# Gated graph network, one core: r's two halves ahead of the candidate's product on TensorE, r ahead of a cast on ScalarE

## Chip, cores and metric

One core of one Trainium2 chip. The metric is the device time of one execution in microseconds (us), the median of the runs shown. The kernel takes the whole problem in one launch.

## What is computed

64 graphs of 128 nodes with 128 channels pass through five layers of a gated graph network (message, aggregation over the adjacency matrix, GRU cell); then comes a residual sum and a layer norm. Cut to what matters:

```python
A = (adj != 0)
h = x
for l in range(5):
    m = h @ weight[l]
    agg = einsum('bij,bid->bjd', A, m)
    gi, gh = agg @ w_ih.T + b_ih, h @ w_hh.T + b_hh
    r = sigmoid(i_r + h_r)
    z = sigmoid(i_z + h_z)
    n = tanh(i_n + r * h_n)
    h = (1 - z) * n + z * h
out = layernorm(x + h * mask)
```

## The kernel before

**Tiles and steps.** Four graphs side by side make a tile of 128x512 (channels by 4 x 128 nodes); 16 tiles times 5 layers are 80 steps, worked off one per slot. Five tiles are in flight in turn, so that a step's own predecessor lies five slots back. Every state `hT` and every aggregate is split into a high and a low fp16 part, and each product is three matmuls of 512 columns (`three_pass`: high x high, high x low, low x high; lines 315 to 317). The message weight is folded into the gate weights ahead of the loop (`u_hi`, `u_lo`), so that a slot has only products with the state's parts `h_parts` (weights `whh`) and with the aggregate's parts `g_hi`, `g_lo` (weights `u`).

**A slot on TensorE** (`slot(s)`, PE in the profile), in program order: P_r from the state (called r-state below), P_hn from the state (the candidate's product), P_r from the aggregate (r-aggregate, which closes P_r), the aggregation of the next step into P_agg (lines 327 and 329, eight matmuls of 128 columns), P_z from the state, P_in from the aggregate, P_z from the aggregate. Now and then something follows: a turn of finished states for the output (`turn`), a spread of peaks, a fold of weights.

**The other engines' slot s**, each in its own program order, bound to one another by semaphores only:

- ScalarE (ACT): `z_gate(s-1)` (line 425), `n_gate(s-1)` (439), `state_high(s+3)` (455, the fp16 cast of a state for three slots later), `r_gate(s)` (434), `aggregate_high(s+1)` (446, g_hi), then now and then `scaled_start` (459) or `unscale` (471).
- VectorE (DVE): `minus_change(s-1)` (527), a first group of extras, `reset_hidden(s)` (542, tile `t_sb`), `aggregate_low(s+1)` (553, g_lo), `candidate(s)` (548), `new_state(s-1)` (534), a second group of extras. The extras are few per slot: `adjacency` (558), `largest`, `peaks_of`, `exponents`, `sigmas`, `row_stats` (610), and in slots 51 to 54, 59, 61, 63 and 65 to 69 the short dependent operations of the norm chain (`norm_stage`, lines 621 to 645).
- GpSimd (POOL): `keep_part(s-1)` (778, tile `e_sb`), `state_low(s+3)` (783, the low part of the cast state), then now and then `residual` (800) and `normalize` (806).
- SyncE (SP) issues in order: the transpose of `h_parts(s+3)` into `h_nodes`, loads of later tiles, stores of finished ones.

**Waits that matter here.** The first P_hn matmul waits for t_sb of the slot before (`s_t`, its bank is read by line 542). The first r-aggregate matmul waits for g_lo of its own step (`s_glo`), which VectorE writes right after t_sb of the slot before. `n_gate(s-1)` waits for `candidate(s-1)`, `reset_hidden(s)` for r and P_hn, `aggregate_high(s+1)` for the aggregation, `aggregate_low(s+1)` for g_hi.

Of the kernel before, what the change touches and what calls it, by code (L numbers as in the profile page):

```python
# [29 lines left out]
def gated_graph_layers(  # L30
# [24 lines left out]
    GR, GZ, GN = 0, 1, 2  # L55
# [23 lines left out]
    def done(step):  # L79

        return step + 1
# [54 lines left out]
    with ctx:  # L136
        def sb(name, shape, dt=fp32):
            return ctx.enter_context(nc.sbuf_tensor(name, shape, dt))

        def ps(name):  # L140
            return ctx.enter_context(nc.psum_tensor(name, [128, W], fp32))
# [10 lines left out]
        whh_hi = sb("whh_hi", [128, GATES * C], fp16)  # L152
        whh_lo = sb("whh_lo", [128, GATES * C], fp16)
# [48 lines left out]
        P_hn, P_r, P_z, P_T = ps("P_hn"), ps("P_r"), ps("P_z"), ps("P_T")  # L202
# [15 lines left out]
        s_hn, s_r, s_in, s_z, s_agg = sem("s_hn"), sem("s_r"), sem("s_in"), sem("s_z"), sem("s_agg")  # L218
        s_rsig, s_zsig, s_ntanh, s_ghi, s_hhi = sem("s_rsig"), sem("s_zsig"), sem("s_ntanh"), sem("s_ghi"), sem("s_hhi")
        s_t, s_u, s_v, s_h, s_glo = sem("s_t"), sem("s_u"), sem("s_v"), sem("s_h"), sem("s_glo")  # L220
# [8 lines left out]
        def gate(ap, g):  # L229
            return ap[:, g * C:(g + 1) * C]  # L230
# [81 lines left out]
        @block.tensor  # L312
        def _(pe):
            def three_pass(bank, w_hi, w_lo, m_hi, m_lo, first, last):
                nc.tensor.matmul(bank[:, :], w_hi, m_hi, start=first, stop=False)  # L315
                nc.tensor.matmul(bank[:, :], w_hi, m_lo, start=False, stop=False)  # L316
                return nc.tensor.matmul(bank[:, :], w_lo, m_hi, start=False, stop=last)  # L317

            def aggregate(step):
                t, b = TILE[step], buf(step)  # L320
                pe.wait_ge(s_node[b], 16 * BUF_USES[step])
                if LAYER[step] == 0:
                    pe.wait_ge(s_A, t + 1)
                if step >= 2:
                    pe.wait_ge(s_glo, done(step - 2))
                for q in range(PER_TILE):
                    nc.tensor.matmul(graph(P_agg[step % 2], q), graph(hi(h_nodes[b]), q), graph(A[t], q),  # L327
                                     start=True, stop=False)
                    mm = nc.tensor.matmul(graph(P_agg[step % 2], q), graph(lo(h_nodes[b]), q), graph(A[t], q),  # L329
                                          start=False, stop=True)  # L330
                mm.then_inc(s_agg, 1)

            def turn(rank):
                t = RANKED[rank]
                pe.wait_ge(s_h, done(FINAL[t]))
                if rank == 0:
                    pe.wait_ge(s_peaks, 5)
                elif rank in (12, 14):
                    pe.wait_ge(s_glo, done(STEPS - 2 if rank == 12 else STEPS - 1))
                else:  # L340
                    pe.wait_ge(s_peaks, min(7, 5 + (rank > 1) + (rank > 2)))
                    pe.wait_ge(s_unscaled, {13: 12, 15: 13}.get(rank, rank))
                for b in range(PER_TILE):
                    mm = nc.tensor.transpose(graph(turn_bank(rank), b), graph(hT[t], b), ident[:, :])
                mm.then_inc(s_T, 1)

            def spread(bank, batch):
                t0, t1 = BATCHES[batch]
                pe.wait_ge(s_peak, t1)
                for i, t in enumerate(range(t0, t1)):  # L350
                    mm = nc.tensor.transpose(graph(bank, i), column(peak, t).to_broadcast([128, 128]), ident[:, :])
                mm.then_inc(s_spread, 1)

            def fold(bank, l):
                nc.tensor.matmul(bank[:, 0:GATES * C], wT_sb[:, l, :], wih_sb, start=True, stop=True).then_inc(s_fold, 1)

            def slot(s):
                b, l = buf(s), LAYER[s]
                h = hi(h_parts[b]), lo(h_parts[b])
                g = g_hi[s % 2][:, :], g_lo[s % 2][:, :]  # L360
                pe.wait_ge(s_hlo, done(s))
                if s >= 1:
                    pe.wait_ge(s_rsig, done(s - 1))
                three_pass(P_r, gate(whh_hi, GR), gate(whh_lo, GR), *h, True, False)
                if s >= 1:
                    pe.wait_ge(s_t, done(s - 1))
                three_pass(P_hn, gate(whh_hi, GN), gate(whh_lo, GN), *h, True, True).then_inc(s_hn, 1)
                if TILE[s] == 0:
                    pe.wait_ge(s_ulo, l + 1)
                pe.wait_ge(s_glo, done(s))  # L370
                three_pass(P_r, gate(u_hi[l], GR), gate(u_lo[l], GR), *g, False, True).then_inc(s_r, 1)
                if s + 1 < STEPS:
                    aggregate(s + 1)
                if s in TURN_EARLY:
                    turn(TURN_EARLY[s])
                if s >= 1:
                    pe.wait_ge(s_zsig, done(s - 1))
                three_pass(P_z, gate(whh_hi, GZ), gate(whh_lo, GZ), *h, True, False)
                if s >= 2:
                    pe.wait_ge(s_h, done(s - 2))  # L380
                three_pass(P_in[s % 2], gate(u_hi[l], GN), gate(u_lo[l], GN), *g, True, True).then_inc(s_in, 1)
                three_pass(P_z, gate(u_hi[l], GZ), gate(u_lo[l], GZ), *g, False, True).then_inc(s_z, 1)
                if s in FOLD:
                    pe.wait_ge(s_ulo, FOLD[s])
                    fold(P_T, FOLD[s])
                if s in SPREAD:
                    if SPREAD[s] == 3:
                        pe.wait_ge(s_ulo, LAYERS)
                    else:
                        pe.wait_ge(s_peaks, SPREAD[s])  # L390
                        pe.wait_ge(s_unscaled, sum(slot < s for slot in TURN))
                    spread(P_T, SPREAD[s])
                if s in TURN:
                    turn(TURN[s])

            pe.wait_ge(s_ident, 1)
            spread(P_hn, 0)
            pe.wait_ge(s_wpeak, 1)
            for c in range(3):
                mm = nc.tensor.transpose(graph(P_r, c), column(w_peak, c).to_broadcast([128, 128]), ident[:, :])  # L400
            mm.then_inc(s_wspread, 1)
            pe.wait_ge(s_w, 16)
            pe.wait_ge(s_weight, 16)
            fold(P_in[1], 0)
            fold(P_T, 1)
            spread(P_z, 1)
            pe.wait_ge(s_peaks, 2)
            spread(P_z, 2)
            aggregate(0)
            pe.wait_ge(s_whh_lo, 1)  # L410
            pe.wait_ge(s_wpeaks, 1)
            pe.wait_ge(s_peaks, 3)
            for s in range(STEPS):
                slot(s)
            turn(14)
            turn(15)

        @block.scalar
        def _(act):
# [8 lines left out]
            def r_gate(step):  # L428
                if LAYER[step] == 0:
                    act.wait_ge(s_scale, BATCH_OF[TILE[step]] + 1)  # L430
                act.wait_ge(s_r, done(step))
                if step >= 2:
                    act.wait_ge(s_t, done(step - 2))
                nc.scalar.activation(r_sb[step % 2][:, :], P_r[:, :], ACT.Sigmoid, bias=column(bias_rz, 0),  # L434
                                     scale=scale_col(step, OUT)).then_inc(s_rsig, 1)

            def n_gate(step):
                act.wait_ge(s_u, done(step))
                nc.scalar.activation(P_in[step % 2][:, :], P_in[step % 2][:, :], ACT.Tanh, bias=column(columns_sb, BIH + GN),  # L439
                                     scale=scale_col(step, OUT)).then_inc(s_ntanh, 1)  # L440
# [51 lines left out]
            for s in range(STEPS):  # L492
                if s >= 1:
                    z_gate(s - 1)
                    n_gate(s - 1)
                if s + SPLIT < STEPS:
                    state_high(s + SPLIT)
                r_gate(s)
                if s + 1 < STEPS:
                    aggregate_high(s + 1)  # L500
                if s in FOLD_HIGH:
                    fold_high(P_T, FOLD_HIGH[s])
                if s in START:
                    scaled_start(START[s])
                if s in UNSCALE:
                    unscale(*UNSCALE[s])
                if s in UNSCALE_LATE:
                    unscale(UNSCALE_LATE[s], range(PER_TILE))
# [357 lines left out]
```

## Time and profile before

| | |
|---|---|
| median of 3 runs | 399.4 us (398.93 to 400.52) |
| profiled execution, its own time | 398.8 us |
| its span in the trace | 397.0 us |
| busy: PE, VectorE, ScalarE, GpSimd | 92%, 87%, 73%, 61% |
| first r-state matmul of the slots | 16.6 us |
| the 80 slots end at about | 380 us |

The span is the profiled stretch; 1.8 us of the execution's time lie around it. Matmuls are shown with a duration of 0.38 us, though at full clock one of 512 columns follows another after 0.215 us: their starts, not their durations, tell the pace. A wait is shown beside the instruction that waited, with the engine and line that ended it.

### The profile page before, as it was taken

To read this page: it belongs to the slowest core of one execution; us is meant where nothing else is said; L and a number is where in the kernel's file an instruction comes from. 1 tells how busy PE (TensorE), PEld (TensorE's weight loads), DVE (VectorE), ACT (ScalarE), POOL (GpSimd) and SP (SyncE) were. 2 spreads that over 40 slices of the span, in tenths; PEclk is the share of its full clock that TensorE was granted. 3 is DMA by queue.
4 is the path that set the end of the run, shared out by engine and by line. 5 is a ranking of instruction groups with operands and counts; after the bars stand their busy time and mean duration, and the time that the engine had idled before them with its cause. 6 is when DMAs were issued, how large, how long until landed. Compare 5 with 4: busy or idle time off the path is not lost.

```text
span 397.0 us, 6872 instructions
## 1 busy us (share of the span) xinstructions
PE 366.8 (92%) x2173; PEld 188.1 (47%) x2173; DVE 344.0 (87%) x658; ACT 287.9 (73%) x492; POOL 242.7 (61%) x265
## 2 busy tenths in 40 slices
PE   2599999999999999999999999999999999999940
PEld 1255555554445555555555555545554444555520
DVE  7767778999987779989999878998999999787796
ACT  2577767767879677776787888778777666867743
POOL 1465544556566546574674747559877678875453
PEclk9699999999999999999999999999999999999975
DMA  8755445554456455565432233222343344545004
GB/s 242 151 115 125 107 107 121 132 119 107 108 120 145 108 112 129 132 96 122 85 72 54 54 69 66 55 53 55 80 82 82 84 87 91 110 106 105 3 1 132
DMA packets 119251, 38.95 MB, mean 98 GB/s; under 512 B 85680, under 2 KB 119088, under 8 KB 119216
## 3 DMA queue, kind: packets, MB, share of 16 engines
q1 hardware_dynamic: 119216, 38.52, 45.5%
q8 instruction: 17, 0.28, 0.3%
q14 instruction: 18, 0.15, 0.1%
HBM read 13.34 MB, written 4.19 MB: 44 GB/s over the span
## 4 chain that ended last, share of the span: by engine, by line
PE 67%; DVE 21%; issue 6%; ACT 3%; DMA 1%; DVEq 0%; SPq 0%; ACTq 0%
PE P_r L315 6%; PE P_r L316 6%; PE P_r L317 6%; PE P_z L317 6%; PE P_z L316 6%; PE P_z L315 6%; DVE t_sb L542 4%; PE P_hn L315 3%; PE P_agg L327 3%; PE P_agg L329 3%; PE P_hn L316 3%; PE P_hn L317 3%; PE P_in L315 3%; PE P_in L317 3%; PE P_in L316 3%
## 5 line engine op out<-in xcount | busy, mean ns | idle before, releaser
L778 POOL TENSOR_TENSOR e_sb<-z_sb,hT 128x512 f32<-128x512 f32 x80 | 101.8, 1273 | 108.6 <-ACT z_sb L425 108.4
L783 POOL TENSOR_TENSOR h_parts<-hT,h_parts 128x512 f16<-128x512 f32 x80 | 94.0, 1175 | 33.5 <-ACT h_parts L455 33.3
L425 ACT ACTIVATE z_sb<-P_z,bias_rz,scale 128x512 f32<-128x512 f32 x80 | 62.3, 779 | 56.8 <-PE P_z L317 56.3
L542 DVE SCALAR_TENSOR_TENSOR t_sb<-P_hn,scale,r_sb 128x512 f32<-128x512 f32 x80 | 59.8, 748 | 30.3 <-ACT r_sb L434 29.4
L439 ACT ACTIVATE P_in<-P_in,columns_sb,scale 128x512 f32<-128x512 f32 x80 | 59.7, 746 | 23.6 <-DVE P_in L548 23.6
L527 DVE SCALAR_TENSOR_TENSOR P_in<-z_sb,P_in 128x512 f32<-128x512 f32 x80 | 55.3, 691 | 13.1 <-ACT P_in L439 12.8
L434 ACT ACTIVATE r_sb<-P_r,bias_rz,scale 128x512 f32<-128x512 f32 x80 | 62.3, 779 | 5.9 <-PE P_r L317 4.5
L534 DVE SCALAR_TENSOR_TENSOR hT<-P_in,scale,e_sb 128x512 f32<-128x512 f32 x80 | 59.2, 740 | 0.1
L553 DVE TENSOR_TENSOR g_lo<-P_agg,g_hi 128x512 f16<-128x512 f32 x80 | 54.3, 679 | 1.6 <-ACT g_hi L446 1.6
L548 DVE TENSOR_TENSOR P_in<-P_in,t_sb 128x512 f32<-128x512 f32 x80 | 55.0, 688 | 0.0
L455 ACT CAST h_parts<-hT 128x512 f16<-128x512 f32 x80 | 48.8, 610 | 0.1
L446 ACT CAST g_hi<-P_agg 128x512 f16<-128x512 f32 x80 | 46.3, 578 | 0.0
L327 PE MATMUL P_agg<-A,h_nodes 128*128 128x128 f16 x320 | 44.7, 220 | 1.5 <-DVE A L558 1.5
L329 PE MATMUL P_agg<-A,h_nodes 128*128 128x128 f16 x320 | 44.7, 220 | 0.0
L327 PEld LDWEIGHTS P_agg<-A,h_nodes 128*128 128x128 f16 x320 | 31.5, 98 | 11.3 <-DMA h_nodes<-h_parts 1.8
L329 PEld LDWEIGHTS P_agg<-A,h_nodes 128*128 128x128 f16 x320 | 31.5, 98 | 9.5 <-issue 0.3
L315 PE MATMUL P_hn<-h_parts,whh_hi 128*128 128x512 f16 x80 | 30.7, 384 | 3.4 <-DVE t_sb L542 3.2
L315 PE MATMUL P_r<-g_hi,u_hi 128*128 128x512 f16 x80 | 30.5, 382 | 0.1
L316 PE MATMUL P_r<-g_lo,u_hi 128*128 128x512 f16 x80 | 30.6, 382 | 0.0
L315 PE MATMUL P_r<-h_parts,whh_hi 128*128 128x512 f16 x80 | 30.6, 382 | 0.0
L316 PE MATMUL P_r<-h_parts,whh_hi 128*128 128x512 f16 x80 | 30.6, 382 | 0.0
L317 PE MATMUL P_r<-h_parts,whh_lo 128*128 128x512 f16 x80 | 30.6, 382 | 0.0
(108 smaller groups left out, 725.4 us busy)
## 6 DMA issues: line engine op xcount, KB each, us to landing
hT<-in_xT SPq DMA_DIRECT2D x16, 256.0 KB, 3.1
adj_sb<-in_adj SPq DMA_DIRECT2D x16, 256.0 KB, 3.9
nodes<-in_x SPq DMA_DIRECT2D x16, 256.0 KB, 3.1
out_h<-nodes SPq DMA_DIRECT2D x16, 256.0 KB, 2.5
h_nodes<-h_parts SPq DMA_TRANSPOSE x80, 3.1
w_sb<-in_w_T SPq DMA_DIRECT2D x1, 384.0 KB, 3.5
wT_sb<-in_weightT SPq DMA_DIRECT2D x1, 320.0 KB, 4.8
columns_sb<-in_columns SPq DMA_DIRECT2D x1, 35.0 KB, 4.8
```

The lines of the kernel that those rows point to most:

```text
L315: nc.tensor.matmul(bank[:, :], w_hi, m_hi, start=first, stop=False)
L316: nc.tensor.matmul(bank[:, :], w_hi, m_lo, start=False, stop=False)
L317: return nc.tensor.matmul(bank[:, :], w_lo, m_hi, start=False, stop=last)
L327: nc.tensor.matmul(graph(P_agg[step % 2], q), graph(hi(h_nodes[b]), q), graph(A[t], q), start=True, stop=False)
L329: mm = nc.tensor.matmul(graph(P_agg[step % 2], q), graph(lo(h_nodes[b]), q), graph(A[t], q), start=False, stop=True)
L425: nc.scalar.activation(z_sb[step % 2][:, :], P_z[:, :], ACT.Sigmoid, bias=column(bias_rz, 1), scale=scale_col(step, OUT)).then_inc(s_zsig, 1)
L434: nc.scalar.activation(r_sb[step % 2][:, :], P_r[:, :], ACT.Sigmoid, bias=column(bias_rz, 0), scale=scale_col(step, OUT)).then_inc(s_rsig, 1)
L439: nc.scalar.activation(P_in[step % 2][:, :], P_in[step % 2][:, :], ACT.Tanh, bias=column(columns_sb, BIH + GN), scale=scale_col(step, OUT) ...
L534: nc.vector.scalar_tensor_tensor(out=hT[TILE[step]][:, :], in0=P_in[step % 2][:, :], scalar=scale_col(step, NEG), in1=e_sb[step % 2][:, :] ...
L542: nc.vector.scalar_tensor_tensor(out=t_sb[step % 2][:, :], in0=P_hn[:, :], scalar=scale_col(step, BHN), in1=r_sb[step % 2][:, :], op0=ALU. ...
L778: nc.gpsimd.tensor_tensor(e_sb[step % 2][:, :], z_sb[step % 2][:, :], hT[TILE[step]][:, :], ALU.mult).then_inc(s_e, 1)
L783: nc.gpsimd.tensor_tensor(lo(h_parts[buf(step)]), hT[TILE[step]][:, :], hi(h_parts[buf(step)]), ALU.subtract).then_inc(s_hlo, 1)
```

## The change

On TensorE r-aggregate moves ahead of P_hn, together with its wait for g_lo; P_hn keeps its wait for t_sb and now stands right ahead of the aggregation. On ScalarE `r_gate(s)` moves ahead of `state_high(s+3)`. No instruction is added or taken away.

```diff
                 three_pass(P_r, gate(whh_hi, GR), gate(whh_lo, GR), *h, True, False)
-                if s >= 1:
-                    pe.wait_ge(s_t, done(s - 1))
-                three_pass(P_hn, gate(whh_hi, GN), gate(whh_lo, GN), *h, True, True).then_inc(s_hn, 1)
                 if TILE[s] == 0:
                     pe.wait_ge(s_ulo, l + 1)
                 pe.wait_ge(s_glo, done(s))
                 three_pass(P_r, gate(u_hi[l], GR), gate(u_lo[l], GR), *g, False, True).then_inc(s_r, 1)
+                if s >= 1:
+                    pe.wait_ge(s_t, done(s - 1))
+                three_pass(P_hn, gate(whh_hi, GN), gate(whh_lo, GN), *h, True, True).then_inc(s_hn, 1)
                 if s + 1 < STEPS:
                     aggregate(s + 1)
@@
                     z_gate(s - 1)
                     n_gate(s - 1)
+                r_gate(s)
                 if s + SPLIT < STEPS:
                     state_high(s + SPLIT)
-                r_gate(s)
                 if s + 1 < STEPS:
                     aggregate_high(s + 1)
```

## Rows read from the trace of the kernel before

**Rows 1.** Page, part 1: busy time, share of the span, instructions.
```profile
PE 366.8 (92%) x2173; PEld 188.1 (47%) x2173; DVE 344.0 (87%) x658; ACT 287.9 (73%) x492; POOL 242.7 (61%) x265
```
**Rows 2.** Waits of PE's weight loads: waiter, releaser, total us, times, longest.
```profile
PEld P_hn L315 <- DVE t_sb L542: 10.6, 17, 1.4
...
PEld P_r L315 <- DVE g_lo L553: 3.8, 15, 0.3
```
**Rows 3.** Timeline of PE, slot 24 (no extras): start us, duration, instruction.
```profile
126.08 0.38 PE L315 MATMUL P_r<-h_parts,whh_hi 128*128 128x512 f16 x1
...
127.38 0.38 PE L315 MATMUL P_r<-g_hi,u_hi 128*128 128x512 f16 x1
...
130.41 0.38 PE L315 MATMUL P_r<-h_parts,whh_hi 128*128 128x512 f16 x1
```
**Rows 4.** Timeline of ScalarE in the same slot.
```profile
127.05 0.74 ACT L439 ACTIVATE P_in<-P_in,columns_sb,scale 128x512 f32<-128x512 f32 x1
127.71 0.61 ACT L455 CAST h_parts<-hT 128x512 f16<-128x512 f32 x1
128.23 0.78 ACT L434 ACTIVATE r_sb<-P_r,bias_rz,scale 128x512 f32<-128x512 f32 x1
128.91 0.58 ACT L446 CAST g_hi<-P_agg 128x512 f16<-128x512 f32 x1
```
**Rows 5.** Timeline of VectorE in the same slot.
```profile
127.82 0.69 DVE L527 SCALAR_TENSOR_TENSOR P_in<-z_sb,P_in 128x512 f32<-128x512 f32 x1 [0.43 <-ACT P_in L439]
129.11 0.75 DVE L542 SCALAR_TENSOR_TENSOR t_sb<-P_hn,scale,r_sb 128x512 f32<-128x512 f32 x1 [0.59 <-ACT r_sb L434]
129.78 0.68 DVE L553 TENSOR_TENSOR g_lo<-P_agg,g_hi 128x512 f16<-128x512 f32 x1
```
**Rows 6.** Timeline of GpSimd in the same slot.
```profile
127.22 1.27 POOL L778 TENSOR_TENSOR e_sb<-z_sb,hT 128x512 f32<-128x512 f32 x1 [1.95 <-ACT z_sb L425]
128.45 1.16 POOL L783 TENSOR_TENSOR h_parts<-hT,h_parts 128x512 f16<-128x512 f32 x1
```
**Rows 7.** Timeline of VectorE, slot 63 (starts at 302.17): norm chain, then t_sb.
```profile
305.24 1.08 DVE L640 TENSOR_TENSOR newton<-newton,minus_half 128x12 f32<-128x12 f32 x1
306.35 1.19 DVE L642 SCALAR_TENSOR_TENSOR rstd<-newton,rstd 128x12 f32<-128x12 f32 x1
307.46 0.74 DVE L542 SCALAR_TENSOR_TENSOR t_sb<-P_hn,scale,r_sb 128x512 f32<-128x512 f32 x1
```
**Rows 8.** Timeline of GpSimd in slot 63.
```profile
305.13 1.16 POOL L783 TENSOR_TENSOR h_parts<-hT,h_parts 128x512 f16<-128x512 f32 x1
306.24 1.27 POOL L800 TENSOR_TENSOR nodes<-plain,nodes 128x512 f32<-128x512 f32 x1
```
**Rows 9.** Timeline of PE, slot 64: first P_hn matmul, idle ahead of it.
```profile
308.26 0.39 PE L315 MATMUL P_hn<-h_parts,whh_hi 128*128 128x512 f16 x1 [0.95 <-DVE t_sb L542]
```
**Rows 10.** Timeline of VectorE, slot 52: a norm operation with GpSimd idle.
```profile
254.25 0.18 DVE L640 TENSOR_TENSOR newton<-newton,minus_half 128x20 f32<-128x20 f32 x1
```
**Rows 11.** The adjacency line by itself: durations in ns, shortest, median, longest.
```profile
L558 DVE TENSOR_SCALAR A<-adj_sb x16: 409/654/1410, 15.2 to 186.5; 128x512 f16<-128x512 f32 x16
```
**Rows 12.** Page, part 6: transposes of the state's parts, median us to landing.
```profile
h_nodes<-h_parts SPq DMA_TRANSPOSE x80, 3.1
```
**Rows 13.** Timeline of PE at the start, slot 0.
```profile
15.76 0.26 PE L327 MATMUL P_agg<-A,h_nodes 128*128 128x128 f16 x1 [1.47 <-DVE A L558]
...
17.42 0.63 PE L317 MATMUL P_r<-h_parts,whh_lo 128*128 128x512 f16 x1
...
19.39 0.59 PE L315 MATMUL P_r<-g_hi,u_hi 128*128 128x512 f16 x1
```
**Rows 14.** Timeline of VectorE at the start.
```profile
18.55 0.69 DVE L553 TENSOR_TENSOR g_lo<-P_agg,g_hi 128x512 f16<-128x512 f32 x1 [1.60 <-ACT g_hi L446]
```
**Rows 15.** Stretches: length, busy PE, PEld, DVE, ACT, POOL, granted clock (1.00 is 2.4 GHz), DMA share, GB/s.
```profile
19.30:20.60 1.30, 1.24 (x4) 0.44 (x4) 0.83 (x2) 1.30 (x3) 1.30 (x6) 0.50 0.07 13
20.70:24.10 3.40, 3.40 (x23) 1.77 (x22) 1.95 (x3) 2.13 (x5) 1.18 (x2) 1.00 0.65 121
```

## Prediction

> **What bounds the kernel now.** I read the page's busy line first: PE is busy for 92% of the span [rows 1]. Its timeline tells what that busy time is. In a slot without extras the matmuls follow one another without a gap: six take 1.30 us (0.217 each) and the slot 4.33 us, from one r-state to the next [rows 3]. Eighty such slots are 346 us of the 397.0 us span, so PE's order is the pace and only what stops PE counts. The waits view names that: the first P_hn product waits for t_sb, 17 times, 10.6 us of the weight loads, and r-aggregate waits for g_lo, 15 times, 3.8 us [rows 2]. A weight load may be over 0.3 us early without harm, so I took the loss from the starts of the matmuls: in slot 64, 308.26 less the start of the last r-state matmul (306.93) less 0.217 is 1.11 us, the largest [rows 9]. There are 14 such stops: 0.75 us together in slots 16 to 20, 0.88 in slots 54 and 55, 3.68 in slots 60 to 70; **5.3 us** in all. All lie where VectorE has extras between line 527 and t_sb. g_lo ends 0.60 us after t_sb, so that r-aggregate, 0.65 us later in PE's queue, just finds it.
>
> **Part 1, the order on PE.** The work stays the same; the waits meet PE at other places. r-aggregate now wants g_lo 0.65 us earlier. P_hn wants t_sb 0.65 us later and never waits, as g_lo stands behind t_sb on VectorE. So PE's stop is now set by g_lo, against a deadline 0.65 us after the slot's start (r-state's length). In a stopped slot r-aggregate starts at the same time as before (g_lo's end plus 0.06), and P_hn follows where it used to be done: up to **0.60 us** is lost, less whatever VectorE is earlier. Queued behind the new wait are P_hn, the aggregation and the rest of the slot; ScalarE's r waits for it, and VectorE for r.
>
> In slot 24 g_lo of the next step ends at 130.46, 0.05 us after the next slot's start [rows 3, 5]; deadline 0.65, so the 60 or so slots like this one have 0.5 us to spare and cost nothing. That cover goes where extras push g_lo out by more.
>
> **Part 2, the order on ScalarE.** In slot 24 the cast starts at 127.71 and r at 128.23 [rows 4]. P_r will be complete 0.65 us earlier, so r starts at 127.71 and the cast 0.68 us later (r's pace, 128.91 less 128.23); g_hi stays at 128.91 and ends at 129.49. t_sb comes at 128.59 in place of 129.11 (0.88 us after r, as now), and g_lo is then bound by g_hi: 129.52 in place of 129.78, **0.26 us earlier** [rows 4, 5]. A slot that is catching up (tanh, cast, r, t_sb, g_lo, sum, tanh) loses the cast from its loop and gains 0.24 us more.
>
> The cast's followers move 0.68 us back: GpSimd's line 783, then SP's transpose. The loads and stores behind it on SP are for later slots. In slot 24 line 783 ends at 129.61 [rows 6], its transpose takes 3.1 us to land [rows 12], and the aggregation that reads it comes two slots on, at about 136.7: 3.9 us to spare, 3.2 after. Nothing.
>
> **What the later line 783 does for VectorE** decides the middle of the kernel. In slot 63 a norm operation of 128x12 took 1.08 us beside line 783 and ended with it (306.32 against 306.29), and the next took 1.19 beside line 800 [rows 7, 8]; one of 128x20 with GpSimd idle took 0.18 [rows 10]. The adjacency, one tile shape, takes 0.41 to 1.41 [rows 11]. So each extra that finds line 783 running loses up to 1 us, and t_sb, g_lo and PE with it. Today line 778 ends at 128.49 and 783 begins at 128.45 [rows 6], while the extras begin at about 128.42 (127.82 plus 0.60): a tie. After the change 783 begins at 129.09 and leaves 0.6 us free; a free adjacency takes 0.41 of it; from the 0.18 I estimate 0.3 for a pair of dependent norm operations and 0.65 for the five of the first stages. The Trainium skill, page "SBUF — State Buffer", section "Who interferes with whom", states that VectorE and GpSimd share a port pair that the first to start holds for a whole instruction, and that an operation of VectorE with two SBUF inputs contends with a GpSimd one that reads SBUF. These rows agree. If the delay were VectorE's own, the gap would be worth nothing: the first rival's sum.
>
> **Stop by stop:**
>
> - Slots 13 to 20: with g_lo 0.26 us earlier the second group (exponents, sigmas) begins at 0.96 us of its slot (1.85 us after g_lo's start, three operations later), ahead of line 778 at 1.14 (127.22), and the adjacency falls in the gap; t_sb then ends in time. 0.75 us saved. Slots 39 and 44, which have no stop but where g_lo ends over 1.0 us into the slot, come free in the same way; else 0.25 us each.
> - Slots 51 to 54 and 66 to 69 have a pair of norm operations in both groups. The second group's meets line 778 in every other slot, line 527 comes late, and the first group's then meets line 783 in spite of the gap: 783 ends 4.17 us into the slot, the pair at 4.47, g_lo at 5.82, that is 1.49 into the next, a stop of 1.49 + 0.06 - 0.65 = 0.90 us (0.74 where a turn shifted the slot by 0.44). In the slot after that tanh is late, 778 is long over, and no stop follows. Two at 0.74 and two at 0.90 make 3.28 us; the single norm slots 59, 61, 63 and 65 come free.
> - Before: 0.88 + 3.68 = 4.56 us. So 1.3 us saved, bounds: all 4.56 saved (every operation fits), or the first rival's loss.
>
> **Part 3, the start.** Slot 0's P_hn now runs while PE waits for the first g_lo: after the last r-state matmul at 17.42, P_hn's three, 0.43 us each at this clock, fill the time up to 19.13, and r-aggregate starts at 19.39 [rows 13], g_lo having ended at 19.24 [rows 14]. After the change PE stands idle from 17.85 to 19.30 and P_hn follows r-aggregate. At full pace that is 0.65 less 0.09: **0.56 us**, the lower end. The clock is the upper one. It stood at 0.50 up to 20.6 and at 1.00 from 20.7 on, after PE had been at work since 15.76 with one break of a quarter of a us [rows 13, 15]. With the idle 1.45 us in the middle the rise may come later; if as long after 19.30 as it came after 15.76 (4.9 us), at 24.2, then 3.5 us run at half pace and 1.8 us are lost. The slots from 1 to 13 have no stop, so nothing takes it back. I take the upper end, **2.35 us**, since the break is long against the work on either side, and keep 0.56. The Trainium skill, page "TensorE: Matmul & The Clock Gate", Part 1, states that the throttled state is the default and that activity releases it. That speaks against this change; by it the sum is the one I take, without it 1.8 us lower.
>
> **The sum.** 397.0 + 2.35 - 0.75 - 1.3 = 397.3 us of span, 399.1 with the 1.8 us around it. The profiled execution (398.8) is 0.6 us under the median of 399.4, so I predict **399.6 us**: no change, two shifts that cancel.
>
> **Rivals.**
>
> 1. *Slower: the extras stay late.* The mechanism is Part 1 alone, in slots 13 to 20, 39, 44, 53 to 55 and 59 to 70. If GpSimd's line 783 meets the extras again (778 is late itself, or the gap is taken by another extra), VectorE keeps its time and each of these five stretches loses up to 0.60 us at its last stop, less 0.24 for each slot that catches up: 0.1 + 0.25 + 0.25 + 0.6 + 0.3 = 1.5 us, at most 3.0. With the start that is 3.85: **403.3 us** (401.5 with the early clock). It decides as soon as g_lo ends over 0.6 us into a slot. For it: the blocked cases stand in the trace, and the first norm stages fill the gap to 0.05 us. Against it: r's start and with it line 783's move in every slot.
> 2. *Faster: all stops go.* If the second group also escapes line 778 (its margin in a plain slot is 0.2 us), all 5.3 us go: 399.4 + 2.35 - 5.3 = **396.5 us**, 394.7 with the early clock. For it: plain slots would be free for 0.5 us or more. Against it: the pairs in slots 51 to 54 and 66 to 69 depend on one another and take 0.3 us.
> 3. *r moves nowhere,* since ScalarE is late: then Part 1 alone again. In slot 24 ScalarE is free at 127.71 and P_r would be ready by 127.6; I give it no chance of its own.
>
> **How the numbers follow.** A measurement of this kernel can tell 0.5%, 2.0 us: faster is below 397.4, slower above 401.4. The forecast has a chance of 0.5, its own range from 397.8 (early clock) to 401.4 (half of rival 1's losses beside it); rival 1 has 0.3 and rival 2 0.2. The range from 396.4 to 402.8 leaves out the far half of rival 1's and the lower part of rival 2's. Faster 0.2, same 0.5, slower 0.3.
>
> **What would show it.** r's start 0.5 us nearer to the slot's start, t_sb too, g_lo only 0.26; P_hn without waits for t_sb and r-aggregate with waits for g_lo, near 3 us of them in matmul starts, in slots 53, 55, 68 and 70; adjacencies near 0.42 us in slots 13 to 19; the granted clock rising near 24 us in place of 20.7. It is wrong if stops appear in plain slots, if the adjacencies stay over 1 us, if the rise does not move, or if line 778 begins to wait.

## Result and profile after

The changed kernel takes 397.37 us (median of 13 runs, 396.49 to 398.29), the kernel before 399.0 (13 runs as well): a ratio of 0.9954, 95% interval 0.9942 to 0.9966, some 1.8 us faster. The forecast was 399.6. The profiled execution took 397.47 us with a span of 395.7, against 398.8 and 397.0: 1.3 us less. An execution of either kernel starts in one of two ways, told by its mean granted clock: 397.7 us at 0.971 and 396.9 near 0.983 with the change, 399.5 near 0.973 and 398.7 near 0.985 before (35 executions beside the experiments), so that the gain is 1.8 us in both.

The page's busy line and its chain, to set beside [rows 1]:

```profile
PE 365.7 (92%) x2173; PEld 189.8 (48%) x2173; DVE 330.1 (83%) x658; ACT 285.2 (72%) x492; POOL 243.1 (61%) x265
...
PE 87%; DVE 8%; issue 2%; ACT 1%; DMA 1%; POOL 1%; SPq 0%; DVEq 0%; ACTq 0%; POOLq 0%
```

VectorE is busy 13.9 us less with the same 658 instructions: for at least a part of that time they had been held, as the adjacencies below show.

The waits of PE's weight loads, which answer to [rows 2]:

```profile
PEld P_r L315 <- DVE g_lo L553: 2.5, 3, 1.1
...
PEld P_r L315 <- issue: 2.2, 1, 2.2
```

P_hn no longer waits for t_sb. r-aggregate waits for g_lo three times in place of fifteen; the wait put down to issue is the one in slot 0. From the starts of the matmuls the stops are 0.1 us in slot 54 and 0.74 each in slots 68 and 70, 1.6 us in place of 5.3.

A slot without extras, slot 24, from the timeline of each engine, which answers to [rows 3 to 6]:

```profile
127.82 0.38 PE L315 MATMUL P_r<-h_parts,whh_hi 128*128 128x512 f16 x1
...
128.46 0.38 PE L315 MATMUL P_r<-g_hi,u_hi 128*128 128x512 f16 x1
...
128.78 0.74 ACT L439 ACTIVATE P_in<-P_in,columns_sb,scale 128x512 f32<-128x512 f32 x1
...
128.96 1.27 POOL L778 TENSOR_TENSOR e_sb<-z_sb,hT 128x512 f32<-128x512 f32 x1 [1.33 <-ACT z_sb L425]
...
129.11 0.38 PE L315 MATMUL P_hn<-h_parts,whh_hi 128*128 128x512 f16 x1
...
129.44 0.78 ACT L434 ACTIVATE r_sb<-P_r,bias_rz,scale 128x512 f32<-128x512 f32 x1
...
129.55 0.70 DVE L527 SCALAR_TENSOR_TENSOR P_in<-z_sb,P_in 128x512 f32<-128x512 f32 x1 [0.70 <-ACT P_in L439]
...
130.10 0.62 ACT L455 CAST h_parts<-hT 128x512 f16<-128x512 f32 x1
...
130.32 0.75 DVE L542 SCALAR_TENSOR_TENSOR t_sb<-P_hn,scale,r_sb 128x512 f32<-128x512 f32 x1
...
130.61 0.60 ACT L446 CAST g_hi<-P_agg 128x512 f16<-128x512 f32 x1
...
130.80 1.16 POOL L783 TENSOR_TENSOR h_parts<-hT,h_parts 128x512 f16<-128x512 f32 x1 [0.58 <-ACT h_parts L455]
...
131.24 0.69 DVE L553 TENSOR_TENSOR g_lo<-P_agg,g_hi 128x512 f16<-128x512 f32 x1 [0.17 <-ACT g_hi L446]
...
132.15 0.38 PE L315 MATMUL P_r<-h_parts,whh_hi 128*128 128x512 f16 x1
```

The slot still takes 4.33 us. r starts 1.62 us into it (2.15 before), g_hi at 2.79 (2.83 before), g_lo at 3.42 (3.70 before). Line 778 ends at 130.23 and line 783 begins at 130.80: the 0.6 us in which VectorE's first group of extras has the field to itself. The adjacency line by itself, against [rows 11]:

```profile
L558 DVE TENSOR_SCALAR A<-adj_sb x16: 410/420/444, 15.4 to 187.7; 128x512 f16<-128x512 f32 x16
```

No adjacency is held any more.

The start, PE's timeline and then its granted clock by stretches, against [rows 13, 15]:

```profile
17.61 0.63 PE L317 MATMUL P_r<-h_parts,whh_lo 128*128 128x512 f16 x1
19.57 0.58 PE L315 MATMUL P_r<-g_hi,u_hi 128*128 128x512 f16 x1 [1.34 <-DVE g_lo L553]
...
20.80 0.63 PE L315 MATMUL P_hn<-h_parts,whh_hi 128*128 128x512 f16 x1
```

```profile
20.70:24.10 3.40, 3.40 (x15) 1.74 (x14) 1.05 (x2) 1.87 (x3) 1.36 (x2) 0.50 0.40 76
...
24.30:27.00 2.70, 2.70 (x14) 1.24 (x13) 0.89 (x2) 1.20 (x2) 0.34 (x1) 0.98 0.73 161
```

PE stands idle ahead of r-aggregate, and from 20.7 to 24.1 it works at 1.2 GHz where it had 2.4. Slot 0, from one r-state to the next, takes 8.85 us in place of 6.48. So the profiled execution adds up: 397.0 + 2.37 - 5.3 + 1.6 = 395.7 us.

### The profile page after: what moved, and what is told of

It is laid out like the page before. It is cut to its first block, busy times and chain, and to the rows that moved or that the text cites. A ratio compares the mean times of both kernels' runs of the same rounds, so it can differ in the third digit from the quotient of the medians.

```text
span 395.7 us, 6871 instructions
## 1 busy us (share of the span) xinstructions
PE 365.7 (92%) x2173; PEld 189.8 (48%) x2173; DVE 330.1 (83%) x658; ACT 285.2 (72%) x492; POOL 243.1 (61%) x265
## 4 chain that ended last, share of the span: by engine, by line
PE 87%; DVE 8%; issue 2%; ACT 1%; DMA 1%; POOL 1%; SPq 0%; DVEq 0%; ACTq 0%; POOLq 0%
PE P_z L317 8%; PE P_z L316 8%; PE P_z L315 8%; PE P_r L315 8%; PE P_r L317 8%; PE P_r L316 8%; PE P_agg L329 4%; PE P_agg L327 4%; PE P_hn L315 4%; PE P_hn L317 4%; PE P_hn L316 4%; PE P_in L315 4%; PE P_in L317 4%; PE P_in L316 4%; PE P_T L344 1%
## 5 line engine op out<-in xcount | busy, mean ns | idle before, releaser
L783 POOL TENSOR_TENSOR h_parts<-hT,h_parts 128x512 f16<-128x512 f32 x80 | 92.6, 1158 | 63.1 <-ACT h_parts L455 63.1
L553 DVE TENSOR_TENSOR g_lo<-P_agg,g_hi 128x512 f16<-128x512 f32 x80 | 55.2, 690 | 9.4 <-ACT g_hi L446 7.6
L446 ACT CAST g_hi<-P_agg 128x512 f16<-128x512 f32 x80 | 47.6, 595 | 1.1 <-PE P_agg L329 1.1
L317 PE MATMUL P_r<-g_hi,u_lo 128*128 128x512 f16 x80 | 30.6, 382 | 0.0
```

The costliest lines, as they stand in the source:

```text
L783: nc.gpsimd.tensor_tensor(lo(h_parts[buf(step)]), hT[TILE[step]][:, :], hi(h_parts[buf(step)]), ALU.subtract).then_inc(s_hlo, 1)
```

## Experiments

**Theory.** On TensorE the new order only costs: an earlier deadline for g_lo and the start. ScalarE's new order gains, and it gains by way of GpSimd: line 783 comes later and no longer holds VectorE's extras ahead of t_sb. **Rivals:** that the earlier P_r is what gains; that r or g_lo coming earlier is, and line 783 has no part in it; that VectorE has too much work in the slots that stop.

### The order on TensorE alone

The first half of the change's diff, without the second.

> The change's order on TensorE alone; ScalarE keeps the cast ahead of r. Theory (the order on TensorE only costs; the gain comes from r ahead of the cast, which moves GpSimd's line 783 and g_lo): r stays at 2.1 us of a plain slot behind the cast, line 783 meets the extras as before, the stops grow; with the loss at the start (2.4 us, slot 0 of 8.85 us in place of 6.48) 401.5 to 403.5 us against 399.0 before. Rival (the earlier P_r is what gains): below 398.5, stops under 3 us.

Measured: 403.71 us, ratio 1.011 (1.0095 to 1.0126), the slowest of all. Its adjacency line and its largest wait among the weight loads:

```profile
L558 DVE TENSOR_SCALAR A<-adj_sb x16: 410/420/1409, 16.1 to 190.1; 128x512 f16<-128x512 f32 x16
```

```profile
PEld P_r L315 <- DVE g_lo L553: 11.9, 16, 1.4
```

Adjacencies are held again, up to 1.41 us, and from the starts of the matmuls 17 stops behind slot 0 make 8.1 us, 2.8 more than before. In the plain slot 24 r starts at 2.13 us, behind the cast, although P_r is complete at 1.46. The earlier P_r brings nothing by itself.

### The order on ScalarE alone

```diff
+                r_gate(s)
                 if s + SPLIT < STEPS:
                     state_high(s + SPLIT)
-                r_gate(s)
```

> The change's order on ScalarE alone; TensorE keeps P_hn ahead of the r-aggregate product. Theory: no loss at the start; in a plain slot r still starts when P_r is complete (2.1 us), the cast and line 783 come 0.7 us or more later, adjacencies near 0.42 us, stops between 0 and 2.5 us in place of 5.3: 394 to 397 us. Rival (both orders are needed, since r waits for P_r): stops as before or more, 399 or slower, g_lo 0.25 us later than before in plain slots.

Measured: 394.73 us, ratio 0.9888 (0.9871 to 0.9905). The same two views:

```profile
L558 DVE TENSOR_SCALAR A<-adj_sb x16: 408/418/460, 15.5 to 185.7; 128x512 f16<-128x512 f32 x16
```

```profile
PEld P_hn L315 <- DVE t_sb L542: 2.1, 3, 1.0
```

Stops of 0.43 and 0.66 us in slots 68 and 70 are all that is left. What the rival saw coming did come: in slot 24 r still waits for P_r (2.15 us), the cast starts at 2.82, g_lo at 3.95, 0.26 us later than before. It costs nothing, since g_lo has 1.3 us on PE with P_hn ahead of it. One half of the change is worth 4.4 us, the other costs 4.6; together they gain 1.8, so the halves are not independent: with line 783 out of the way there is less for the earlier deadline to hit.

### Line 783 later, and nothing else

The kernel before, with one wait more on GpSimd:

```diff
             def state_low(step):
                 pool.wait_ge(s_hhi, done(step))
+                if step >= SPLIT:
+                    pool.wait_ge(s_rsig, done(step - SPLIT))
```

> The kernel before with one more wait: GpSimd's line 783 waits for r of its slot, so that it starts near 3.0 us of a plain slot in place of 2.4. Nothing else is moved. Theory (line 783 beside VectorE's extras is what makes t_sb late): adjacencies near 0.42 us in slots 14 to 19, stops 1 to 3.5 us in place of 5.3, 395.5 to 398 us. Rival (VectorE's own work or r's start makes t_sb late): 399.0, adjacencies still over 0.8 us.

Measured: 395.54 us, ratio 0.9906 (0.9888 to 0.9925). Here r, g_hi and g_lo of a plain slot start where they did before (2.14, 2.82 and 3.69 us); line 783 starts at 3.06 in place of 2.37.

```profile
L558 DVE TENSOR_SCALAR A<-adj_sb x16: 409/418/445, 16.7 to 187.4; 128x512 f16<-128x512 f32 x16
```

```profile
PEld P_hn L315 <- DVE t_sb L542: 2.8, 3, 1.1
```

Making GpSimd wait for 0.7 us in each slot makes the kernel 3.7 us faster. That is the cause by itself: not r, not g_lo, but where line 783 stands against VectorE's extras. Stops of 0.79, 0.22 and 0.82 us are left, in slots 54, 68 and 70.

### Slot 0 in the order of before

The change, with P_hn ahead of the wait for g_lo in slot 0 alone.

```diff
+                def candidate_of_state():
+                    if s >= 1:
+                        pe.wait_ge(s_t, done(s - 1))
+                    three_pass(P_hn, gate(whh_hi, GN), gate(whh_lo, GN), *h, True, True).then_inc(s_hn, 1)
+
+                early = s in (0,)
+                if early:
+                    candidate_of_state()
                 if TILE[s] == 0:
                     pe.wait_ge(s_ulo, l + 1)
                 pe.wait_ge(s_glo, done(s))
                 three_pass(P_r, gate(u_hi[l], GR), gate(u_lo[l], GR), *g, False, True).then_inc(s_r, 1)
-                if s >= 1:
-                    pe.wait_ge(s_t, done(s - 1))
-                three_pass(P_hn, gate(whh_hi, GN), gate(whh_lo, GN), *h, True, True).then_inc(s_hn, 1)
+                if not early:
+                    candidate_of_state()
```

> The change, but slot 0 keeps the order of before on TensorE. Theory: slot 0 takes 6.5 us in place of 8.85, the granted clock rises near 20.7 us, all else as with the change: 395.0 us (397.4 less 2.4). Rival (the start's loss is taken back later anyway): 397.4.

Measured: 395.36 us, ratio 0.9897 (0.9881 to 0.9914); slot 0 takes 6.67 us and the later stops are the change's own (0.08, 0.74, 0.74). The loss at the start is real and is not taken back: 2.0 us by the medians, 2.3 by the ratios.

### Slot 0 filled

```diff
+                if s == 0:
+                    three_pass(P_hn, gate(whh_hi, GN), gate(whh_lo, GN), *h, True, True)
                 pe.wait_ge(s_glo, done(s))
                 three_pass(P_r, gate(u_hi[l], GR), gate(u_lo[l], GR), *g, False, True).then_inc(s_r, 1)
```

> The change, with three more matmuls in slot 0 that do P_hn once ahead of the wait for g_lo; their result is overwritten by the P_hn that follows the r-aggregate product. PE has no break there, and only the order is late by one product. Theory (the loss at the start is 0.6 us of order and 1.8 us of a clock that rises later): the clock rises near 20.7 us, slot 0 takes 7.0 to 7.1 us, 395.6 us (397.4 less 1.8). Rival (the clock does not depend on that break, and the loss is the order alone): 397.4.

Measured: 396.1 us, ratio 0.993 (0.9913 to 0.9947), between the two. The granted clock by stretches:

```profile
19.00:21.40 2.40, 2.34 (x7) 0.63 (x6) 1.58 (x3) 1.95 (x4) 2.40 (x7) 0.50 0.07 14
21.50:24.00 2.50, 2.50 (x19) 1.33 (x17) 1.27 (x2) 1.77 (x3) 0.96 (x1) 1.00 0.45 83
```

With matmuls that do no more than fill the break the clock is up by 21.5 us, and slot 0 takes 7.15 us. Work that is thrown away makes the kernel faster: the break keeps the clock down, beside the order's own loss. In the profiled executions slot 0 is 1.7 us shorter. By the ratios the filling is worth 0.24%, 1.0 us, where 1.8 was expected; the intervals overlap a little, so that its size is less sure than its sign.

### Norm operations ahead of the new state

The change, with the second group's norm operations moved ahead of line 534, where GpSimd has ended line 783 and not begun line 778.

```diff
                 candidate(s)
+                if s in CHAIN:
+                    batch, first = CHAIN[s]
+                    for i in range(first + 2, min(first + 4, CHAIN_STAGES)):
+                        norm_stage(batch, i)
                 if s >= 1:
                     new_state(s - 1)
@@
-                if s in CHAIN:
-                    batch, first = CHAIN[s]
-                    for i in range(first + 2, min(first + 4, CHAIN_STAGES)):
-                        norm_stage(batch, i)
```

> The change, with the second group's norm operations moved from behind new_state to ahead of it, where GpSimd's line 778 has not begun. Theory (the last stops, 1.5 us in slots 54, 68 and 70, come from the second group meeting line 778 and so the first group meeting line 783): no stops over 0.2 us, 395.9 us (397.4 less 1.5). Rival (VectorE has simply too much work in those slots): stops stay at 1 us or more, 396.9 or slower.

Measured: 395.74 us, ratio 0.9928 (0.9908 to 0.9948), and not one stop behind slot 0. What the move takes away is seen in the changed kernel, slots 67 and 68 (VectorE, GpSimd, then PE):

```profile
320.67 1.26 POOL L778 TENSOR_TENSOR e_sb<-z_sb,hT 128x512 f32<-128x512 f32 x1
...
320.80 1.16 DVE L633 TENSOR_SCALAR minus_half<-var_eps 128x12 f32<-128x12 f32 x1
...
322.51 1.15 POOL L783 TENSOR_TENSOR h_parts<-hT,h_parts 128x512 f16<-128x512 f32 x1 [0.58 <-ACT h_parts L455]
...
322.55 1.14 DVE L638 TENSOR_TENSOR newton<-rstd 128x12 f32<-128x12 f32 x1
...
325.24 0.39 PE L315 MATMUL P_r<-g_hi,u_hi 128*128 128x512 f16 x1 [0.57 <-DVE g_lo L553]
```

An operation of the second group is held to the end of line 778, so the first group finds line 783 running in spite of the gap, and PE stops. VectorE had enough time: it was in the wrong place.

### One small operation more in slot 51

The forecast had stops of 0.74 us in slots 53 and 55 that did not come. In the changed kernel's slot 52:

```profile
252.96 0.17 DVE L630 SCALAR_TENSOR_TENSOR var_eps<-gap_square,var_eps 128x20 f32<-128x20 f32 x1
252.97 1.29 POOL L778 TENSOR_TENSOR e_sb<-z_sb,hT 128x512 f32<-128x512 f32 x1 [1.33 <-ACT z_sb L425]
253.16 1.13 DVE L633 TENSOR_SCALAR minus_half<-var_eps 128x20 f32<-128x20 f32 x1
...
255.09 0.18 DVE L640 TENSOR_TENSOR newton<-newton,minus_half 128x20 f32<-128x20 f32 x1
...
255.13 1.16 POOL L783 TENSOR_TENSOR h_parts<-hT,h_parts 128x512 f16<-128x512 f32 x1 [0.86 <-ACT h_parts L455]
```

The first norm operation began 0.01 us ahead of line 778 and took 0.17. The next, line 633, was held to the end of line 778 all the same; but line 640, in the first group, began 0.04 us ahead of line 783 and took 0.18. To see what hangs on these hundredths, one tiny operation was put ahead of t_sb in slot 51:

```diff
+                if s == 51:
+                    nc.vector.tensor_reduce(spare[:, :], peaks[:, 0:1], AX.X, ALU.max)
                 reset_hidden(s)
```

> The change, with one operation more on VectorE in slot 51 ahead of t_sb, a maximum over one column into a spare tile, 0.1 to 0.2 us. Theory (the stops that were forecast for slots 53 and 55 stayed away because an operation of slot 52 began 0.01 us ahead of line 778): it now begins behind 778, line 527 comes near 2.4 us of slot 52, and stops of 0.5 to 0.8 us stand in slot 53 and perhaps 55: 397.9 to 398.9 us. Rival (those stops were never due): 397.4 to 397.6, no stop before slot 54.

Measured: 398.49 us, ratio 0.9993 (0.9982 to 1.0004). Slots 51 to 53 (the lines of TensorE, ScalarE and VectorE shown here stand one lower there, GpSimd's three: 781 is line 778, 786 is 783):

```profile
250.33 0.15 DVE L725 TENSOR_REDUCE spare<-peaks 128x1 f32<-128x1 f32 x1
250.40 0.74 DVE L543 SCALAR_TENSOR_TENSOR t_sb<-P_hn,scale,r_sb 128x512 f32<-128x512 f32 x1
...
252.86 1.26 POOL L781 TENSOR_TENSOR e_sb<-z_sb,hT 128x512 f32<-128x512 f32 x1 [1.33 <-ACT z_sb L426]
252.91 1.25 DVE L631 SCALAR_TENSOR_TENSOR var_eps<-gap_square,var_eps 128x20 f32<-128x20 f32 x1
...
255.01 1.16 POOL L786 TENSOR_TENSOR h_parts<-hT,h_parts 128x512 f16<-128x512 f32 x1 [0.89 <-ACT h_parts L456]
...
255.16 1.04 DVE L641 TENSOR_TENSOR newton<-newton,minus_half 128x20 f32<-128x20 f32 x1
...
257.52 0.39 PE L316 MATMUL P_r<-g_hi,u_hi 128*128 128x512 f16 x1 [0.23 <-DVE g_lo L554]
```

The operation puts t_sb 0.07 us back (250.33 to 250.40). The norm operation now starts 0.05 us behind GpSimd's and takes 1.25 us. Both kernels have an operation held to the end of line 778, so this race alone is worth only some 0.2 us: line 527 starts 2.20 us into the slot in place of 2.02. But with that delay line 640 starts 0.15 us behind line 783 and takes 1.04 us, and this makes t_sb and g_lo late. Stops of 0.39 and 0.60 us stand in slots 53 and 55, and most of the change's gain is gone.

### Faster versions

ScalarE's order alone with all second groups moved as above:

> ScalarE's new order alone, with the norm operations moved as in the run before. Theory: its last stops (1.1 us in slots 68 and 70) go as well: 393.7 us, the fastest of all. Rival (the later new_state takes it back): 394.7 or slower.

Measured: 394.26 us, ratio 0.9884 (0.9866 to 0.9902): not to be told from ScalarE's order alone. The stops of slots 68 and 70 went, and one of 0.57 us came in slot 55. So the groups were moved in slots 66 to 69 alone:

> ScalarE's new order alone, with the second group's norm operations ahead of new_state in slots 66 to 69 only. Theory: the stops of 1.1 us in slots 68 and 70 go, the one of 0.6 us in slot 55 that moving all of them brought does not come: no stops, 393.7 us (394.7 less 1.1). Rival (moving them only shifts the collisions): 394.7.

Measured: **393.99 us**, ratio 0.9874 (0.9851 to 0.9897), no stops. And the change with slot 0 as before and all second groups moved:

> The change with slot 0 in the order of before on TensorE and the second group's norm operations ahead of new_state. Theory (the two losses are separate and add up): no stops, clock near 20.7 to 22.5 us, 393.5 to 394.0 us, as fast as ScalarE's order alone with no stops, since in plain slots the order on TensorE costs and brings nothing. Rival (TensorE's order gains something once nothing stops it): below 393.2.

Measured: **393.72 us**, ratio 0.9867 (0.9841 to 0.9894), no stops. The two beat both kernels and cannot be told apart: once nothing stops PE, its order is worth nothing that these runs can tell.

## Why the prediction missed

**Part 1, right.** P_hn never waits for t_sb and r-aggregate waits for g_lo. The order alone came to 403.71 us, where the first rival, which was this mechanism alone, had 403.3. That the two lie so near is in part luck: the stops grew by 2.8 us where that rival had reckoned 1.5, at most 3.0, and the start and the level of before were put too high.

**Part 2, right.** r was to start 0.52 us earlier and did so by 0.53; g_lo 0.26 earlier, measured 0.28; line 783 at 3.0 us of the slot, measured 2.98. The transposes cost nothing.

**The later line 783, right, and larger than all else.** It was argued from [rows 7 to 11] and shown by the run that moves line 783 alone. The Trainium skill, page "SBUF — State Buffer", section "Who interferes with whom", states that whichever of the two engines starts first holds the shared pair for the whole instruction; slot 52 with and without the 0.07 us shows it, 0.17 against 1.25 us.

**Stop by stop: the step that failed.** Slots 13 to 20 and 60 to 64 came free as said, and 39 and 44 stayed free. For slots 51 to 54 and 66 to 69 the forecast was "Two at 0.74 and two at 0.90 make 3.28 us". Measured: 0.1, and two at 0.74, 1.6 us. The two at 0.90 were mis-sized: t_sb follows 0.15 to 0.17 us after the end of the operation that line 783 held, where 0.3 was reckoned, and g_lo ends 5.67 us into the slot and not 5.82. The two at 0.74 were not there. The step that failed for them is "the first group's then meets line 783 in spite of the gap": in slot 52 the second group did meet line 778, and line 527 came late, at 2.02 us of its slot against 1.74 in slot 24, but the first group's pair started at 2.61 and 2.82, the second of them 0.04 us ahead of line 783 at 2.86, and was not held. In slot 53 the second of its pair was held, and the 0.1 us came of that. The trace of before could not settle a race of hundredths, and the prediction should have given both outcomes, 1.5 us apart, a place of their own; its bounds for this term were all or nothing instead. Most of the miss is here: 1.7 us of the 2.2 between 399.6 and 397.37.

**Part 3, right in its mechanism, and its size a little too large for the median.** In the profiled execution the loss was 2.37 us (forecast 2.35). Slot 0 took 8.85, 8.08, 7.88 and 7.91 us in the four profiled kernels with the new order there and no filling, and 5.86 to 6.90 in the seven with the old one. Set side by side by the mean granted clock, 8.85 stands against 6.48 to 6.90 (five kernels, 6.66 in the mean; clocks 0.971 to 0.976) and 7.96 in the mean of three against 5.99 in the mean of two (0.981 to 0.984): 2.2 and 2.0 us. The order of before in slot 0 alone gave back 2.0 us by the medians. The clock rose 5.7 to 7.6 us after the first r-state matmul with the break, 2.8 to 5.0 without it and 4.2 with the break filled. The Trainium skill, page "TensorE: Matmul & The Clock Gate", Part 1, has activity release the clock; the filled slot agrees, with 1.00 from 21.5 us on.

**The rest.** The median of before was 399.0 over more runs, not 399.4: 0.4 us of the forecast's height. The sum was also rounded down by 0.1: 0.3 us above 399.4 is 399.7. The range, 396.4 to 402.8, held the time. The sign was missed: two shifts of opposite sign, each known to a us or two, were called equal, and the lesser weight went to the side of the gain although the start had been taken at its upper end. Stops (1.7 us), level (0.4) and start (some 0.2) make up the miss.

## What to carry to other kernels

Look at what an engine holds for another before moving work on a third: the best part of this change was a cast on ScalarE that put off a GpSimd instruction, and a plain wait on GpSimd did nearly as well. Split a change that has two halves, since here one half gained 4.4 us and the other cost 4.6 alone. Where small operations race a long one for the same port, move them to a stretch where the long one cannot be, and keep the first product of a kernel in the order that fills its first wait.

## What the runs showed of the hardware that was not expected

The hold is not for operations with two inputs from SBUF alone: line 633, 128x12 with one, took 1.16 us beside line 778. An operation that put t_sb back by 0.07 us in one slot cost 1.1 us of 397 by the medians, of which stops show 0.9, through starts that were hundredths of a us ahead of GpSimd's and then behind them. And three matmuls of no use, put into a break, made the kernel about 1 us faster, as the clock rose earlier.
